# Early readings on ScalarE's queue, and three chunk buffers in the second phase of a recommendation tower

### Which function is being tuned?

```python
e = stack([tbl_f[ids[:, f]] for f in range(39)], axis=1)      # 2048 x 39 x 64
delta = einsum('uf,bfe->bue', inner_w, e)                     # 128 units
z = sum(delta * delta, axis=-1)                               # 2048 x 128
h = concatenate([z, dense_ctx], axis=1)                       # dense_ctx: 2048 x 16
h = maximum(h @ W_top1 + b_top1, 0.0)                         # 144 x 512
h = maximum(h @ W_top2 + b_top2, 0.0)                         # 512 x 256
y = h @ W_top3                                                # 256 x 1
```

### Which lines change?

Five things change together. The early readings go from SyncE's queue to ScalarE's, issued behind units 13, 23, 32, 34, 39, 40, 42 and 43, with pieces of 16, 4 and 1 fields where there were 8, 8, 5 and 1, and a reading of a single field is cut into 16 parts. The last four units are reordered, so that both fields of the first half come before both of the second. The two-bank buffers of products go from two to three, with one turn bank and one bank for the layers (the last pair's layers use free product banks). The work between chunks (layers, turns) moves from behind every second or fourth chunk to behind chunks 2, 5, 8, 11 and 14, and the last layer of pair q - 1 from the end of pair q to chunk 2 of pair q + 1. One of the 25 turns of phase 1 moves to phase 2, and some of the others shift by a unit. The ring of three squares in SBUF is in both kernels.

```diff
-FIELDS_READ = ((0, 8, 8), (8, 16, 16), (16, 21, 21))
-GATHERED_READ = {7: 0, 12: 1}
+EARLY_READS = {13: (0, "gathered"), 23: (1, "gathered"), 32: (0, "head"), 34: (1, "head"),
+               39: (0, "next"), 40: (1, "next"), 42: (0, "last"), 43: (1, "last")}
...
-LAYER1_IN = (2, 3)
-LAYER2_IN = (5, 6)
-LAYER3_IN = 7
+LAYER1_BEHIND = (5, 8)
+LAYER2_BEHIND = (11, 14)
+LAYER3_BEHIND = 2
...
+    sequence = [(k, g) for k in range(S - 2) for g in range(2)] + [(S - 2, 0), (S - 1, 0), (S - 2, 1), (S - 1, 1)]
...
+    IN_WORK = 3
...
-        work = ctx.enter_context(nc.psum_tensor("work", [P, 4, BANK], F32))
-        turn = ctx.enter_context(nc.psum_tensor("turn", [P, 2, BANK], F32))
-        hid = ctx.enter_context(nc.psum_tensor("hid", [P, 2 * BANK], F32))
+        work = ctx.enter_context(nc.psum_tensor("work", [P, 2 * IN_WORK, BANK], F32))
+        turn = ctx.enter_context(nc.psum_tensor("turn", [P, BANK], F32))
+        hid = ctx.enter_context(nc.psum_tensor("hid", [P, BANK], F32))
...
+        def read_rows(engine, q, f0, f1, done):
+            for h in range(2):
+                to = moved[UP * h + f0:UP * h + f1, q % 2, :, :]
+                of = rows_dram[q, f0:f1, E * h:E * (h + 1), :]
+                if f1 - f0 == 1:
+                    engine.dma_start(to.rearrange("f (a e) b -> f a (e b)", a=HEAD),
+                                     of.rearrange("f (a e) b -> f a (e b)", a=HEAD)).then_inc(done, 16)
+                else:
+                    engine.dma_start(to.rearrange("f e b -> f (e b)"), of.rearrange("f e b -> f (e b)")
+                                     ).then_inc(done, 16)
...
@@ the loop of units on ScalarE
+                if u in EARLY_READS:
+                    q, what = EARLY_READS[u]
+                    if what == "gathered":
+                        read_groups(act, q, range(TURNS), early_loaded[q])
+                    elif what == "head":
+                        all_kept(act, (unit_at[HEAD - 1, 0], unit_at[HEAD - 2, 0]))
+                        read_rows(act, q, 0, HEAD, early_loaded[q])
+                    elif what == "next":
+                        all_kept(act, (unit_at[S - 3, 0], unit_at[S - 4, 0]))
+                        read_rows(act, q, HEAD, S - 2, early_loaded[q])
+                    else:
+                        all_kept(act, (unit_at[S - 2, 0], unit_at[S - 1, 0]))
+                        for f in (S - 2, S - 1):
+                            read_rows(act, q, f, f + 1, early_loaded[q])
...
@@ product on TensorE (and the same index in square on ScalarE)
-                at_least(pe, squared, n - 1)
+                at_least(pe, squared, n - IN_WORK + 1)
...
-                    last = nc.tensor.matmul(work[:, 2 * (n % 2) + h, :], w_sb[rows, :],
+                    last = nc.tensor.matmul(work[:, 2 * (n % IN_WORK) + h, :], w_sb[rows, :],
...
@@ turn_fields on TensorE
-                if i >= 2:
-
-                    pe.wait_ge(turn_copied, i - 1)
+                at_least(pe, turn_copied, i)
```

More of the change, by code:

```diff
@@ L72, in dlrm_tower @@
     UNITS = 2 * S
+    sequence = [(k, g) for k in range(S - 2) for g in range(2)] + [(S - 2, 0), (S - 1, 0), (S - 2, 1), (S - 1, 1)]
+    unit_at = {kg: u for u, kg in enumerate(sequence)}
+    begins = [sum(blocks[k] for k, g in sequence[:u]) for u in range(UNITS + 1)]
+    HEAD = 16
     RING = 20
@@ L81, in dlrm_tower @@
     CHUNKS = E // CHUNK_E
-    SLOTS = CHUNKS // 2
+    IN_WORK = 3
     QUARTERS = 4
@@ L88, in dlrm_tower @@
     MAIN = ROWS - ROWS % 16
-    assert len(TURN_BEHIND_UNIT) + len(TURN_IN_SLOT) == PAIRS * TURNS and U == P and F <= UP and 2 * E == P
+    assert len(TURN_BEHIND_UNIT) + len(TURN_BEHIND_CHUNK) == PAIRS * TURNS and U == P and F <= UP and 2 * E == P
     assert HALF == 2 * BANK and CHUNK_E * P == BANK and KD * len(STACK) == P
@@ L200, in block_number @@
         def block_number(k, g, c):
-            return before[k] + g * blocks[k] + c
-        def unit_end(u):
-            return before[u // 2] + (u % 2 + 1) * blocks[u // 2]
+            return begins[unit_at[k, g]] + c
         def fields_of(g):
@@ L213, in units_out, with reads_of, all_kept, all_turned @@
             return 16 * (u // STAGES + 1)
+        def reads_of(gs):
+            whole = sum(len(fields_of(g)) == TURN for g in gs)
+            return (whole > 0) + (whole < len(gs))
+        EARLY_DMAS = 2 * (1 + 1 + 2 + reads_of(range(TURNS)))
+        def all_kept(engine, units):
+            for u in units:
+                engine.wait_ge(unit_kept[u % STAGES], units_out(u))
+        def all_turned(engine, q, gs):
+            for g in gs:
+                i = q * TURNS + g
+                engine.wait_ge(turn_out[i % TURNED_IN], turns_out(i))
+        def read_rows(engine, q, f0, f1, done):
[8 more added lines that the diff above has]
+                                     ).then_inc(done, 16)
+        def read_groups(engine, q, gs, done):
+            all_turned(engine, q, gs)
+            f0 = S + gs[0] * TURN
+            f1 = f0 + TURN * sum(len(fields_of(g)) == TURN for g in gs)
+            if f1 > f0:
+                read_rows(engine, q, f0, f1, done)
+            if reads_of(gs) > (f1 > f0):
+                read_rows(engine, q, f1, F, done)
+        def hid1_of(q, m):
+            bank = work[:, 0, :] if q == PAIRS - 1 and m >= M1 // 2 else hid[:]
+            return bank[:, m % 2 * PB:(m % 2 + 1) * PB]
+        def hid2_of(q, m):
+            bank = work[:, 1, :] if q == PAIRS - 1 else hid[:]
+            return bank[:, m * PB:(m + 1) * PB]
+        def y_of(q):
+            bank = work[:, 2, :] if q == PAIRS - 1 else hid[:]
+            return bank[0:1, 0:PB]
         def freed(n):
@@ L237, in keep_unit @@
                 sp.wait_ge(unit_moved, u + 1)
-                k, g = divmod(u, 2)
+                k, g = sequence[u]
                 sp.dma_start(rows_dram[QH * g:QH * (g + 1), k, :, :].rearrange("q p b -> p q b"),
@@ L249, in keep_turn @@
                              turned_sb[:, i % TURNED_IN, 0:n, :]).then_inc(turn_out[i % TURNED_IN], 16)
[L251 to L279, removed]
             def load_quarter(q, r):
                 if r == 0:
-                    wait_units(S - 1, q // QH)
+                    all_kept(sp, (UNITS - 1, UNITS - 2) if q >= QH else (UNITS - 3, UNITS - 4))
                     if q not in LATE:
-                        wait_turned(q, range(TURNS))
+                        all_turned(sp, q, range(TURNS))
                 sp.wait_ge(delta_ready, (q - 2) * CHUNKS + (r + 1) * CQ)
@@ L290, in load_quarter @@
                     for f0, f1 in ((0, cut), (cut, top)):
-                        sp.dma_start(moved[UP * h + f0:UP * h + f1, q % 2, es, :],
-                                     rows_dram[q, f0:f1, E * h + es.start:E * h + es.stop, :]
-                                     ).then_inc(loaded[q % 2][r], 16)
+                        sp.dma_start(
+                            moved[UP * h + f0:UP * h + f1, q % 2, es, :].rearrange("f e b -> f (e b)"),
+                            rows_dram[q, f0:f1, E * h + es.start:E * h + es.stop, :].rearrange("f e b -> f (e b)")
+                            ).then_inc(loaded[q % 2][r], 16)
             def store_y(q):
@@ L315, in _ @@
                 sp.dma_start(dst, src.rearrange("d (c x) -> (d c) x", c=CUTS)).then_inc(flat_loaded, 16)
[L316 to L332, removed]
+            for u, (k, g) in enumerate(sequence):
+                keep_unit(u)
+                if u in TURN_BEHIND_UNIT:
+                    keep_turn(*TURN_BEHIND_UNIT[u])
+                if g == 0 and k + TABLES_IN < S:
+                    load_table(k + TABLES_IN)
+                if g == 0 and k + IDS_IN < S:
+                    load_ids(k + IDS_IN)
+                if (k, g) == (1, 1):
                     for dst, src in ((w1z_sb[:], w1z), (w2_sb[:], w2.rearrange("(k p) n -> p k n", p=P)),
@@ L335, in _ @@
                         sp.dma_start(dst, src).then_inc(mlp_loaded, 16)
-                if k == 3:
+                if (k, g) == (3, 1):
                     sp.wait_ge(flat_step, FLAT_STEPS)
                     sp.dma_start(flat_parts, flat_split).then_inc(flat_stored, 16)
-                if 4 <= k < 4 + len(STACK):
+                if g == 1 and 4 <= k < 4 + len(STACK):
                     sp.wait_ge(flat_stored, 16)
@@ L350, in _ @@
             for q in range(PAIRS):
[L351 to L355, removed]
+                for c in range(CHUNKS):
+                    if (q, c) in TURN_BEHIND_CHUNK:
+                        keep_turn(*TURN_BEHIND_CHUNK[q, c])
+                    if (q, c) in LATE_BEHIND_CHUNK:
+                        p, gs = LATE_BEHIND_CHUNK[q, c]
                         sp.wait_ge(delta_ready, (p - 1) * CHUNKS)
[L357 to L360, removed]
+                        read_groups(sp, p, gs, late_loaded[p % 2])
+                    if c % CQ == CQ - 1 and q + 2 < PAIRS:
+                        load_quarter(q + 2, c // CQ)
+                    if c == CQ and q > 1:
```

(90 more changed lines are left out.)

21 lines of the change are left out of this document (8 added, 13 removed), and 6 rows, old and new, of the table TURN_BEHIND_UNIT.

### What did one profiled run look like?

The page is one execution under the profiler, slowest core; times in us unless marked ns, Lnnn a source line. Parts: engine busy times, 40 slices in busy tenths (PEclk is TensorE's granted clock), DMA queues, the critical chain, the costliest instruction groups (busy, mean ns, idle before and its releaser), DMA issues.

```text
span 549.1 us, 8448 instructions
## 1 busy us (share of the span) xinstructions
PE 490.2 (89%) x3208; PEld 238.2 (43%) x3208; DVE 345.1 (63%) x576; ACT 220.1 (40%) x313; POOL 315.8 (58%) x280
## 2 busy tenths in 40 slices
PE   3999999692999599977999919999999999999986
PEld 1555555351555255534555503345343444444334
DVE  5887676252675477616778005666878787878871
ACT  3222222111122122202221106557878787787862
POOL 4788778777877788777788778887730000000000
PEclk9999999975999799996999965559999999999997
DMA  7586759977469745885532534555756536742000
GB/s 203 175 225 181 191 142 191 193 108 169 130 191 149 221 116 133 170 122 147 148 100 71 100 90 90 132 132 119 151 135 150 124 76 113 124 96 53 2 0 0
DMA packets 64252, 70.89 MB, mean 129 GB/s; under 512 B 10016, under 2 KB 52214, under 8 KB 62388
## 3 DMA queue, kind: packets, MB, share of 16 engines
q1 hardware_dynamic: 55220, 60.76, 46.2%
q0 software_dynamic: 8704, 8.93, 9.2%
q10 hardware_dynamic: 288, 0.66, 0.5%
HBM read 49.53 MB, written 20.79 MB: 128 GB/s over the span
## 4 chain that ended last, share of the span: by engine, by line
PE 76%; DMA 15%; ACT 4%; DVE 3%; SPq 1%; issue 1%; DVEq 0%
PE work L601 37%; PE work L632 23%; DMA table<-tbl 11%; PE hid L651 6%; PE turn L615 3%; ACT onehot L421 3%; PE hid L645 3%; DMA rows_dram<-stage 2%; PE hid L659 1%; PE work L583 1%; DVE onehot L503 1%; PE hid L643 1%; DMA emb<-ids_by_field 1%; DMA moved<-rows_dram 1%; DVE table L486 1%
## 5 line engine op out<-in xcount | busy, mean ns | idle before, releaser
L382 POOL DMA_INDIRECT emb<-tbl,idx x272 | 315.1, 1158 | 88.0 <-issue 82.6
L601 PE MATMUL work<-onehot,parts 125*64 125x512 bf16 x2256 | 258.4, 390 | 27.3 <-DVE onehot L503 27.3
L518 DVE TENSOR_TENSOR onehot<-onehot 128x1024 f32<-128x1024 f32 x120 | 147.0, 1225 | 78.1 <-ACT onehot L421 70.7
L601 PEld LDWEIGHTS work<-onehot,parts 125*64 125x64 bf16 x2256 | 131.1, 113 | 147.0 <-ACT stage L406 28.6
L632 PE MATMUL work<-moved,w_sb 39*128 39x512 f32 x512 | 146.0, 699 | 15.6 <-DMA moved<-rows_dram 11.2
L503 DVE TENSOR_SCALAR onehot<-ids_all,row_of 125x1024 bf16<-125x1024 f16 x384 | 156.8, 479 | 2.0 <-PE work L601 1.9
L421 ACT ACTIVATE onehot<-work 128x1024 f32<-128x1024 f32 x128 | 126.3, 1023 | 53.4 <-PE work L632 52.3
L406 ACT COPY stage<-work 128x512 f32<-128x512 f32 x44 | 25.8, 586 | 197.1 <-PE work L601 193.8
L632 PEld LDWEIGHTS work<-moved,w_sb 39*128 39x128 f32 x512 | 49.1, 208 | 88.1 <-issue 46.5
L486 DVE TENSOR_TENSOR table<-table,parts 125x512 f32<-125x512 f32 (+1 forms) x22 | 16.3, 741 | 82.4 <-ACT parts L395 82.4
L395 ACT CAST parts<-table 125x512 bf16<-125x512 f32 (+1 forms) x22 | 14.5, 659 | 48.1 <-DMA table<-tbl 48.1
(11 more groups left out here) (24 smaller groups left out, 53.1 us busy)
## 6 DMA issues: line engine op xcount, KB each, us to landing
rows_dram<-stage SPq DMA_DIRECT2D x44, 256.0 KB, 2.8
moved<-rows_dram SPq DMA_DIRECT2D x44, 256.0 KB
ids_all<-ids_fp SPq DMA_DIRECT2D x21, 512.0 KB, 5.0
rows_dram<-turned_sb SPq DMA_DIRECT2D x32, 256.0 KB, 3.5
emb<-tbl,idx POOLq DMA_INDIRECT x272, 3.6
table<-tbl SPq DMA_DIRECT2D x14, 224.0 KB
moved<-rows_dram SPq DMA_DIRECT2D x6, 512.0 KB
table<-tbl SPq DMA_DIRECT2D x8, 280.0 KB
```

What stands on the lines that cost most here:

```text
L382: nc.gpsimd.indirect_dma_start(emb[:, q % EMB_IN, f, h, :], None, tables[f][:], bass.IndirectOffsetOnAxis(ap=idx[:, 2 * q + h, f:f + 1], a ...
L518: nc.vector.tensor_tensor(whole, first, squares[:, n % SQ_IN, :], ALU.add).then_inc(added, 1)
L601: last = nc.tensor.matmul(work[E * h:E * (h + 1), u % 4, :], parts[:, k % TABLES_IN, part, c * E:(c + 1) * E], onehot[0:ROWS, n % RING, h ...
```

### How fast was the old version?

| | before |
|---|---|
| median of 3 runs | 551.48 us (547.01 to 551.83) |
| the profiled execution: time, span | 550.95 us, 549.1 us |
| TensorE busy in the span | 490.2 us (89%) |
| VectorE, ScalarE, GpSimd busy | 345.1, 220.1, 315.8 us |
| end of phase 1, first product | about 316 us, 326.9 us |
| mean granted TensorE clock | 0.913 of full speed |

### What did the forecast say?

The prediction took TensorE to bound the first phase, with breaks from VectorE's one-hot blocks behind slow table loads. 551.5 - 25 (lookups) - 10 (seam) - 6 (clock) - 3 (buffer, spread, tail) = 507.5, given as 508 us, range 488 to 532.

### Faster or slower?

New time over old: 0.8839, so faster.

The changed kernel takes 486.62 us (median of 4 runs, 485.69 to 488.09) beside 551.65 us before: a ratio of 0.8839, interval 0.8784 to 0.8894. The profiled execution took 488.09 us, with a span of 486.3 us and a mean granted clock of 0.986.

A forecast was written before the change was run, and what follows sets the result against it.

The forecast's parts named there:

- what the clock gives back behind the seam: Pair 0's products after the seam: at full clock VectorE's addition limits 22 chunks, some 11 us less; half counted, 6 us.
- what the third chunk buffer gives: Phase 2: third buffer and spread-out other work take at most TensorE's 4.4 us of waits for squares; 3 us with tail.
- the lookups: Phase 1: readings moved to ScalarE's queue no longer hold up table loads; two thirds of 37 us counted, 25 us.
- The doubt itself: Pair 0 after the seam: products alone may not hold the clock, so half of some 11 us was counted, 6 us.
- The strongest rival of the forecast: Pairs 0 to 3 stay at half clock, readings still choke table loads: about 575 us; slower overall given 0.04.
- The break at the seam: Between phases: first half's last field finishes a unit earlier and readings have their own queue; 10 us off 11.2 us.

### Why was the prediction wrong?

The prediction, 508 us with a range of 488 to 532 us, had the direction and the places right; the time came out at 486.6 us. Most of what it missed lies in two terms that were mis-sized, what the clock gives back behind the seam and what the third chunk buffer gives, and for a third term, the lookups, it named the wrong cause.

**The main cause of the result.** The largest part is the seam between the lookups (phase 1) and the products (phase 2). The break of TensorE there shrank from 11.2 to 0.4 us, and with the break went the half clock behind it: the stretch from the first product to the first layer took 42.0 us at a granted clock of 0.50 and takes 25.3 us at 1.00. That is 27.5 of 62.8 us. With only the last four units back in their old order a break of 5.3 us came back, the same stretch took 41.3 us at 0.50, and the kernel took 508.5 us. Second come the lookups, 22.1 us; third the rest of phase 2, 13.3 us.

**The clock behind the seam was counted as 6 us and was 16.7 us.** This is the step that failed most. The forecast set TensorE's chunk at half the clock (1.75 us) against VectorE's addition (1.225 us), times 22 chunks, some 11 us, and took half of it for doubt whether products alone hold the clock. Both steps were too cautious. Products did hold it in the changed kernel: 1.00 over the whole stretch. And the additions did not bound 22 chunks: the first layer needs only the sum over pair 0 (the first of the eight pairs of sample tiles), which is 15 additions and a fold, while TensorE, with three PSUM and three SBUF buffers ahead of VectorE, has done 22 chunks by then; 25.3 us for 22 chunks is 1.15 us each, below the addition's 1.225.

The doubt itself had a ground. The strongest rival of the forecast (575 us) was that short waits for VectorE in each chunk of pair 0 leave the clock at half through four pairs. It never lasted that long, and the changed kernel shows no dip, but behind such waits there were dips in other traces, with no break of TensorE before them: the clock fell to 0.50 for some 17 us with the second phase put back, for some 6 us with the readings back on SyncE's queue, and for some 3 us with two chunk buffers alone put back and with the head of the rows in its old pieces, each time at the end of pair 0. The 575 us do not follow from that rival's own terms either: with three times 20 us more, and no gain in the lookups or from the clock, it would be 551.5 + 60 - 10 - 3 = 598.5 us.

The Trainium skill, "TensorE: Matmul & The Clock Gate", Part 1, says that a monitor lets the array have the full clock or half of it by how busy it has been; the granted clocks of 1.00 and 0.50 here agree, and breaks of 5.3 and 11.2 us were each followed by 0.50. In one point the trace differs: the clock stayed at 0.50 for those 42 us though TensorE was busy for all of them in its records; the reason stays open.

**The rest of phase 2 was counted as 3 us and was 13.3 us**, 10.9 from the first layer to the last product and 2.4 at the end. The forecast took TensorE's waits for squares (4.4 us) as the ceiling, since the page of the profile showed the engine busy nearly throughout. But each wait also ends a run of products, and the first chunk of a run costs 1.08 us against 0.85 for each further one, which the profile counts as busy. Over the stretch between the first layer and the last product the products' busy time fell from 106.5 to 100.8 us beside the 4.4 us of waits; about 1 us more is that the first layers no longer ran at half the clock. With two buffers in place of three the waits grew to 12.8 us and the kernel took 509.9 us; with three buffers and the layers and turns in their old places it took 493.9 us, and its stretch from the first layer to the last product was only 1.3 us longer. So the third buffer is the cause of nearly all of the 10.9 us, and the spread of the layers and turns pays only on top of it, 1.3 us there and at most 2.4 us at the end.

**The lookups were counted as 25 us and gave 22.1 us, but for the wrong reason.** The forecast said that table loads stand behind the early readings on SyncE's queue and that a queue of their own frees them. With the readings back on SyncE's queue, in the new places and pieces, TensorE waited 10.2 us for one-hot blocks in the run that was traced, against 12.0 us in the changed kernel and 27.3 us before. Of the 22.1 us the waits for blocks are 15.3. With the readings on ScalarE's queue, but the first 16 fields read in pieces of 8 rows behind lookup units 15 and 31 (not 16 rows behind units 32 and 34), one table load took 21.31 us, the waits were 25.8 us, and the kernel took 503.1 us. It is where and in what pieces the rows are read that matters; which of the two was not told apart. The Trainium skill, "DMA: Bandwidth & Descriptors", section "Issuing engines are not separate DMA queues", says that transfers from either engine run on the same 16 DMA engines and interleave; the two runs agree. The Trainium skill, on the same page, section "Rules for kernel authors", says that an outermost dimension below 16 confines a transfer to at most that many engines, which fits pieces of 8 rows against 16; no run here shows it apart from the place of the reading.

**The break at the seam, counted as 10 us, was 10.8 us.** Here the mechanism held: the last field of the first half of the samples is looked up one unit (some 6.6 us) earlier, and the last unit covers its store and the reading, 6.38 us in the chain. The old order alone brings back a break of 5.3 us and not of 11.2; the other 5.9 us were not put down to any one change. The queue has a part here: from SyncE's queue the wait was 1.9 us in the run that was traced, and three further runs of that kernel took 502 to 506 us at clocks of 0.939 to 0.948. That their clock fell at the seam is likely, but they have no trace. If it did, the queue of its own is worth some 16 us in most executions, at the seam and not in the lookups.

### What carries over to other kernels?

Price a short break of TensorE ahead of a stretch that it bounds by what the clock does behind it: here an order of four lookups that saved 5 us of waiting saved 22 us. When a consumer is slower than one piece of a run of producers (1.03 against 0.85 us), count the buffers against the length of the run, and count each wait with the cost of starting the run again, which the profile shows as busy. And before a slow load is laid to its queue, look at what the neighbouring transfers move and how many rows they have; another queue did not help the lookups here, other pieces in another place did. Look for dips of the clock also where a producer waits a little in every piece, and not only behind breaks.

### What was not expected of the hardware?

- At half the clock TensorE was busy in the records throughout (42.00 of 42.00 us before, 41.27 of 41.30 us with the old order of the last four units) and the clock stayed at 0.50 all the same until 2 to 4 us behind the start of the first layer. In phase 1 of the kernel before it came back sooner: after the break that ended at 134.5 us it was 0.50 up to 138 us and 1.00 from 140 us. The stretch that stays low holds fp32 products on 39 rows, two at a time; whether that is the reason was not tried.
- After breaks of 0.4 to 1.9 us at the seam the clock was 1.00 at the start of pair 0 and through most of it in five traces; after 2.0, 5.3 and 11.2 us it was at half from the first product on. With readings on SyncE's queue (1.9 us) one run took 487.8 us and three took 502 to 506 us, and with three buffers and the old spread four runs took 491 to 496 us and one, with the 2.0 us, 508.9 us. The same kernel seems to come out either way; only one execution of each has a trace.
- In four of those five traces the clock fell to 0.50 at the end of pair 0, for 3 to 17 us, with TensorE waiting only for squares just before it: busy for 5.2 of the 6.0 us before the fall with the second phase put back. In the changed kernel TensorE was busy for 6.1 of the 7.0 us from 312 to 319 us, and the clock stayed at 1.00. What decides between them is open.
- A chunk, whose two products stand on separate halves of the rows, takes 0.85 us inside a run of chunks and 1.08 us as the first one behind other work: three in a row take 2.78 us, and one alone 1.08 us.
